# A decoder's linear cross-attention written out tile by tile, with its norm, splits and transposes moved in among the products

### Which function is being tuned?

```python
# x: (2, 512, 512), ctx: (2, 1024, 512), 16 heads of HD = 32, FD = 64 features, float32
x = _layernorm(x + self_attention(x))
q = heads(x, Wq, bq); k = heads(ctx, Wk, bk); v = heads(ctx, Wv, bv)
q_prime = relu(einsum('bhnd,fd->bhnf', q, Wqf))
k_prime = relu(einsum('bhnd,fd->bhnf', k, Wkf)) * mask[:, None, :, None]
kv = einsum('bhnf,bhne->bhfe', k_prime, v)
qkv = einsum('bhmf,bhfe->bhme', q_prime, kv)
qk_sum = einsum('bhmf,bhf->bhm', q_prime, sum(k_prime, axis=2))[..., None]
out = qkv / (qk_sum + 1e-08)
x = _layernorm(x + (out @ Wo.T + bo))      # then the int8 feed-forward part and a last norm
```

### Which lines change?

The norm block behind self-attention goes; its steps are put into the projection block, three tiles ahead of the splits and five between the key projections, and the normed tiles are transposed there. The splitting block goes too: its pieces (the key weights, four context chunks, the value weights, the feature blocks, the query weights) are split in the projection block, three ahead of the products and the others among them. The projections run in the order keys, values, queries, with no hardware loops. In the core, key features of tile t, outer products of tile t-2 and, from tile 8 on, query features of batch 0 stand in turn; the ring of key feature tiles has three places, and all outer products of a batch accumulate side by side in one bank per four head pairs. The numerators follow, with the query features of batch 1 and the transposes of finished tiles among them. The transposing block goes; the weight loads that stood in it start in the core, those of the feed-forward part once the last key features are made.

```diff
-        project_and_norm(c, "cao", None, 0, None, None, last)
...
+        tail = ExitStack()
+        tsb = lambda n, shape, dt=F32: tail.enter_context(nc.sbuf_tensor(f"lx_{n}", shape, dt))
+        Wo = tsb("Wo", [P, DT, D])
+        K = tsb("K", [P, DT * T2])
+        KP = K[:].bitcast(BF16).rearrange("p (a g t) -> p a g t", a=2, g=DT)
         core = ExitStack()
         csb = lambda n, shape, dt=F32: core.enter_context(nc.sbuf_tensor(f"lx_{n}", shape, dt))
+        ffw = c.ffw = FfnWeights(nc, K, tail)
         with core:
...
             Q = csb("Q", [P, 2, DT, T], BF16)
             V = csb("V", [P, CT * HP * VW])
             Vt = V[:].rearrange("p (t h c) -> p t h c", t=CT, h=HP)
...
             BD = csb("BD", [P, 2, 2, HG * FD], BF16)
             proj = ExitStack()
...
                 psb = lambda n, shape, dt=F32: proj.enter_context(nc.sbuf_tensor(f"lx_{n}", shape, dt))
                 C = psb("C", [P, 2, DT, T2], BF16)
                 X = psb("X", [P, 2, DT, T], BF16)
...
+                W = psb("W", [P, 2, 2, DT, D], BF16)
+                project_linear(c, C, X, W, K, KP, Q, V, Vt, BD, FD)
+            linear_core(c, KP, Q, Vt, BD, Wo, FD, HP, VW)
+        ffw.room(tsb)
+        project_and_norm(c, "lxo", c.XT, DT, Wo, c.row("l1x_bo"), last, ffw=ffw)
+def project_linear(c, C, X, W, K, KP, Q, V, Vt, BD, FD):
     nc = c.nc
     st, sb, ps, sem = stage(nc, "lp")
     NK, NQ = T2 // 512, T // 512
...
+    KX, QX = NK * DT, NQ * DT
+    WQ, WK, WV = 0, 0, 1
+    NP = 3 + NK + 1
+    BLOCKS = 2 * HG
+    TURN_AT, SPLIT_X_AT = 6, 7
+    SPLIT_AT = {0: 3, 1: 4, 2: 5, 3: 6}
+    NORM_AT = {3: 5, 4: 6, 5: 7, 6: 8, 7: 9}
     with st:
...
+        stats, mv, std = sb("stats", [P, TT, 6]), sb("mv", [P, TT, 2]), sb("std", [P, TT])
+        bank, pt = ps("bank", [P, 6, D]), ps("t", [P, 2, DT, P])
+        aggregated, root, inverted, normed, turned, x_hi, x_lo = (
+            sem(n) for n in ("aggregated", "root", "inverted", "normed", "turned", "x_hi", "x_lo"))
...
+        stage_k = K[:, 0:DT * D].rearrange("p (k n) -> p k n", k=DT)
+        stage_vq = Q[:].rearrange("p a k t -> p (a k t)").bitcast(F32).rearrange("p (m k n) -> p m k n", m=2, k=DT)
+        stage_c = V[:, 0:DT * T2].rearrange("p (k t) -> p k t", k=DT)
+        stage_b = K[:, DT * T2 - 2 * HG * FD:DT * T2].rearrange("p (m n) -> p m n", m=2)
+        weight = lambda n: c.dram[n].rearrange("(k p) n -> p k n", p=P)
+        csrc = c.dram["ctxT"].rearrange("(k p) t -> p k t", p=P)
...
+        def piece(x):
+            if x == 0:
+                return stage_k, W[:, WK, 0], W[:, WK, 1]
+            if x <= NK:
+                return stage_c[:, :, chunk(x - 1)], C[:, 0, :, chunk(x - 1)], C[:, 1, :, chunk(x - 1)]
+            if x == NK + 2:
+                return stage_b, BD[:, 0], BD[:, 1]
+            m = (WV, WQ)[x // (NP - 1)]
+            return stage_vq[:, m - WQ], W[:, m, 0], W[:, m, 1]
+        def source(x):
+            if x == 0:
+                return weight("l1x_wk")
+            if x <= NK:
+                return csrc[:, :, chunk(x - 1)]
+            return weight(("l1x_wv", "l1x_wq")[x // (NP - 1)])
...
+        @block.sync
+        def _(sp):
+            for x in (*range(NK + 2), NP - 1):
+                sp.dma_start(piece(x)[0], source(x)).then_inc(p_in[x], 16)
+            sp.wait_ge(cleared, 1)
+            for m, n in enumerate(("l1x_wqf", "l1x_wkf")):
+                for j in range(HG):
+                    sp.dma_start(stage_b[j * HD:(j + 1) * HD, m, j * FD:(j + 1) * FD], c.dram[n]).then_inc(p_in[NK + 2], 16)
...
+            def feature(x):
+                if x >= 4:
+                    pe.wait_ge(low, x - 3)
+                if x < KX:
+                    pe.wait_ge(part_lo, 2 + x // DT)
+                else:
+                    pe.wait_ge(part_lo, NP - 1)
+                    pe.wait_ge(x_lo, TT)
+                src, m, n = (C, WK, x // DT) if x < KX else (X, WQ, (x - KX) // DT)
+                g = x % DT
+                part_product(nc, bank[:, x % 4, :], lambda p, k: W[:, m, p, k, g * P:(g + 1) * P],
+                             lambda q, k: src[:, q, k, chunk(n)], DT).then_inc(made, 1)
+            def value(s):
+                pe.wait_ge(part_lo, 2 + NK)
+                if s >= 2:
+                    pe.wait_ge(v_out, s - 1)
+                part_product(nc, bank[:, 4 + s % 2, :], lambda p, k: C[:, p, k, s * P:(s + 1) * P],
+                             lambda q, k: W[:, WV, q, k, :], DT).then_inc(v_ok, 1)
+            def turn(t):
+                pe.wait_ge(normed, t + 1)
+                if t >= 2:
+                    pe.wait_ge(x_lo, t - 1)
+                for f in range(DT):
+                    mm = nc.tensor.transpose(pt[:, t % 2, f, :], c.X[:, t, f * P:(f + 1) * P], c.ident[:])
+                mm.then_inc(turned, 1)
+            for x in range(KX):
+                feature(x)
+                if 0 <= x - TURN_AT < TT:
+                    turn(x - TURN_AT)
+            for s in range(CT):
+                value(s)
+            for x in range(KX, KX + QX):
+                feature(x)
         @block.scalar
         def _(act):
...
+            def root_of(t):
+                act.wait_ge(aggregated, t + 1)
+                nc.scalar.activation(std[:, t:t + 1], mv[:, t, 1:2], ACT.Sqrt, bias=c.eps[:, 0:1]).then_inc(root, 1)
+            def part_high(x):
+                src, hi, lo = piece(x)
+                act.wait_ge(p_in[x], 16 * (BLOCKS if x == NK + 2 else 1))
+                nc.scalar.copy(hi, src).then_inc(part_hi, 1)
+            def x_high(t):
+                act.wait_ge(turned, t + 1)
+                nc.scalar.copy(X[:, 0, :, t * P:(t + 1) * P], pt[:, t % 2]).then_inc(x_hi, 1)
+            def feature_high(x):
+                act.wait_ge(made, x + 1)
+                nc.scalar.activation(dst(0, x), bank[:, x % 4, :], ACT.Identity, bias=bias(x)).then_inc(high, 1)
+            for t in range(3):
+                root_of(t)
+            for x in range(3):
+                part_high(x)
+            for x in range(KX):
+                if 0 <= x - SPLIT_X_AT < TT:
+                    x_high(x - SPLIT_X_AT)
+                feature_high(x)
+                if x in SPLIT_AT:
+                    part_high(SPLIT_AT[x])
+                for t, at in NORM_AT.items():
+                    if at == x:
+                        root_of(t)
+            act.wait_ge(made, KX)
+            part_high(NP - 1)
+            for x in range(KX, KX + QX):
+                feature_high(x)
         @block.vector
         def _(dve):
...
+            V_ = nc.vector
             bv = c.row("l1x_bv").rearrange("p (h c) -> p h c", h=H // 2)
...
+            def measure(t):
+                V_.bn_stats(stats[:, t, :], c.X[:, t, :]).then_inc(measured, 1)
+                dve.wait_ge(measured, t + 1)
+                V_.bn_aggr(mv[:, t, :], stats[:, t, :]).then_inc(aggregated, 1)
+            def finish(t):
+                dve.wait_ge(root, t + 1)
+                V_.reciprocal(std[:, t:t + 1], std[:, t:t + 1]).then_inc(inverted, 1)
+                dve.wait_ge(inverted, t + 1)
+                V_.tensor_scalar(c.X[:, t, :], c.X[:, t, :], mv[:, t, 0:1], std[:, t:t + 1],
+                                 ALU.subtract, ALU.mult).then_inc(normed, 1)
+            def part_low(x):
+                src, hi, lo = piece(x)
+                dve.wait_ge(part_hi, x + 1)
+                V_.tensor_tensor(lo, src, hi, ALU.subtract).then_inc(part_lo, 1)
+            def x_low(t):
+                dve.wait_ge(x_hi, t + 1)
+                V_.tensor_tensor(X[:, 1, :, t * P:(t + 1) * P], pt[:, t % 2], X[:, 0, :, t * P:(t + 1) * P],
+                                 ALU.subtract).then_inc(x_lo, 1)
+            def feature_low(x):
+                dve.wait_ge(high, x + 1)
+                V_.scalar_tensor_tensor(dst(1, x), bank[:, x % 4, :], bias(x), dst(0, x),
+                                        ALU.add, ALU.subtract).then_inc(low, 1)
+            for t in range(3):
+                measure(t)
+            for t in range(3):
+                finish(t)
+            for x in range(3):
+                part_low(x)
+            for x in range(KX):
+                if 0 <= x - SPLIT_X_AT < TT:
+                    x_low(x - SPLIT_X_AT)
+                feature_low(x)
+                if x in SPLIT_AT:
+                    part_low(SPLIT_AT[x])
+                for t, at in NORM_AT.items():
+                    if at == x:
+                        measure(t)
+                        finish(t)
+            part_low(NP - 1)
+            for s in range(CT):
+                dve.wait_ge(v_ok, s + 1)
+                V_.tensor_tensor(Vt[:, s, :, 0:2 * HD], bank[:, 4 + s % 2, :].rearrange("p (h c) -> p h c", h=H // 2), bv,
+                                 ALU.add).then_inc(v_out, 1)
+            for x in range(KX, KX + QX):
+                feature_low(x)
+def linear_core(c, KP, Q, Vt, BD, Wo, FD, HP, VW):
+    nc, ffw = c.nc, c.ffw
```

(186 more changed lines are left out.)

80 lines of the change are left out of this document (2 added, 78 removed).

### What did one profiled run look like?

One profiled execution on the slowest core, in us unless ns is written; L12 is line 12 of the kernel. 1 busy time (PEld: TensorE's weight loads), 2 busy tenths in 40 slices (PEclk: granted clock), 3 DMA queues, 4 the chain that ended last, 5 costly groups with the idle time before them and its releaser, 6 DMA issues. The chain is left out here.

```text
span 2240.5 us, 27747 instructions
## 1 busy us (share of the span) xinstructions
PE 1725.2 (77%) x9206; PEld 874.4 (39%) x9206; DVE 1376.5 (61%) x2692; ACT 1129.1 (50%) x1871; POOL 266.9 (12%) x224
## 2 busy tenths in 40 slices
PE   8986688456666666655756399999997389988998
PEld 4543233223333333342322244545553134774444
DVE  2566487767777777563534678787876432234645
ACT  1775477357777677313535267666775321114411
POOL 0120033300000000111110522121201100001000
PEclk9988798755555555667979599999999789789999
DMA  7477687468989898554773457565753300002001
GB/s 305 152 259 266 215 281 272 118 128 162 161 161 161 161 164 158 131 205 126 181 165 90 126 118 145 100 138 105 145 93 76 118 20 0 1 0 75 1 1 38
DMA packets 541152, 298.24 MB, mean 133 GB/s; under 512 B 465888, under 2 KB 491360, under 8 KB 535776
## 3 DMA queue, kind: packets, MB, share of 16 engines
q1 hardware_dynamic: 535520, 277.65, 50.5%
q0 software_dynamic: 5504, 18.94, 3.0%
HBM read 136.72 MB, written 45.90 MB: 82 GB/s over the span
## 5 line engine op out<-in xcount | busy, mean ns | idle before, releaser
L1154 DVE TENSOR_REDUCE sm_half<-sm_M 128x1 f32<-128x1536 f32 x128 | 224.8, 1756 | 84.8 <-PE sm_M L1111 84.7
L1111 PE MATMUL sm_M<-room 96*128 96x512 bf16 x384 | 184.2, 617 | 117.7 <-ACT sm_count L1180 90.9
L1180 ACT ACTIVATE sm_count<-sm_M,sm_bias,sm_qs 128x1536 int16<-128x1536 f32 x128 | 207.6, 1622 | 0.0
L1180 ACT ACTIVATE sm_count<-sm_F,sm_bias,sm_qs 128x512 int16<-128x512 f32 x128 | 99.5, 777 | 132.7 <-DVE sm_bias L1166 131.2
L1772 PE MATMUL ca_bank<-ca_WH,ca_XH 128*128 128x512 bf16 x384 | 146.8, 382 | 12.2 <-DVE ca_G L1941 12.2
L1129 PEld LDWEIGHTS sm_O<-room,sm_codeT 128*128 128x128 f16 x2048 | 106.6, 112 | 111.0 <-issue 101.7
L1772 PE MATMUL ca_bank<-ca_WH,ca_XL 128*128 128x512 bf16 x384 | 146.7, 382 | 0.0
L1772 PE MATMUL ca_bank<-ca_WL,ca_XH 128*128 128x512 bf16 x384 | 146.7, 382 | 0.0
L1893 ACT ACTIVATE ca_e<-ca_bank,ca_bia,ca_rq 128x128 f32<-128x128 f32 (+3 forms) x128 | 78.7, 615 | 116.0 <-DVE ca_bia L1955 115.3
L1119 PE MATMUL sm_F<-room 96*128 96x512 bf16 x128 | 76.6, 598 | 60.4 <-ACT sm_count L1180 60.4
L2384 PE MATMUL ff_bank<-fw_X,fw_W 128*128 128x512 f16 x512 | 112.7, 383 | 0.0
(11 more groups left out here) (386 smaller groups left out, 3711.4 us busy)
## 6 DMA issues: line engine op xcount, KB each, us to landing
ternary<-room SPq DMA_DIRECT2D x24, 1024.0 KB, 5.0
room<-in_l0f_g SPq DMA_DIRECT2D x8, 2048.0 KB, 10.2
room<-in_l0f_u SPq DMA_DIRECT2D x8, 2048.0 KB, 9.8
room<-in_l0f_d SPq DMA_DIRECT2D x8, 2048.0 KB, 11.0
fx_TW<-ternary SPq DMA_DIRECT2D x4, 3072.0 KB, 10.5
fx_TW<-ternary POOLq DMA_DIRECT2D x24, 512.0 KB, 4.5
room<-key_parts SPq DMA_DIRECT2D x48, 128.0 KB, 2.9
slot_out<-ex_out SPq DMA_DIRECT2D x23, 256.0 KB, 2.2
```

The source lines that it names most:

```text
L1111: mm = nc.tensor.matmul(pM[:, u % 2, q * 512:(q + 1) * 512], QS[:, u * P:(u + 1) * P], keys(u, FEW + q * 512), start=True, stop=True)
L1154: nc.vector.tensor_reduce(half[:, u, 0:1], pM[:, u % 2, :], AX.X, ALU.max).then_inc(m_max, 1)
L1180: nc.scalar.activation(count[:, u % 3, part], src, ACT.Exp, bias=bias[:, u:u + 1], scale=qs[:, u:u + 1], accum_out=esum[:, n, u:u + 1]).th ...
```

### How fast was the old version?

| | before |
|---|---|
| median of 3 runs | 2241.0 us |
| the profiled execution, by itself | 2242.28 us |
| its span in the profile | 2240.5 us |
| TensorE (PE) busy | 1725.2 us (77%) |
| VectorE (DVE) busy | 1376.5 us (61%) |
| ScalarE (ACT) busy | 1129.1 us (50%) |
| mean granted TensorE clock | 0.803 |

### What was expected?

TensorE was taken to set the time where it has work. From 2241 us, 22 us net came off the front and 32 us off the linear core, giving 2187 us, with a range of 2168 to 2208 us.

### Did it help?

Run time went down by 3.0%.

The changed kernel takes 2176.86 us, the median of 4 runs (2171.0 to 2178.07), against 2242.18 us for the kernel before beside it (2236.89 to 2247.17). The ratio is 0.9704, with a 95% interval of 0.9675 to 0.9733: faster by 65 us. The predicted time was 2187 us, with 2168 to 2208 us as the range.

The account below looks back on a forecast made before the run.

Parts of the forecast that it names:

- The front: Norm to first projection product: about 13 us instead of 46, 33 us less; net 22 us less after charges among the key projections.
- The charge of 11 us for what moved among the key projections: Key projections: eight turned tiles take about 7 us of TensorE, and VectorE's extra work there is charged 4 us.
- The eight turned tiles: Among the key projections: turning eight tiles takes about 7 us of TensorE.
- The 4 us for in-order waits of VectorE: Key projections: VectorE gets over 20 us of extra work there, charged at 4 us.
- The core: Linear core with the separate transposing stage: 89 us against 121 us, 32 us less.
- TensorE's sum: Core at full clock: features 19 us, outer products 27, queries 10, numerators 14, turns 6, together 76 us.
- The allowance of 13 us for start, kept sums, gaps and tail: Core: 13 us for start, the wait for the kept sums, gaps and tail, bringing 76 us to 89 us.
- The clock: Core: first outer products ran alone at half clock, 25 records in 5 us against 47; interleaved, counted at full clock.
- What was to stay as it was: After the core: the out projection and the feed-forward stage stay as they are.
- The way to the other side: Core: float32 products keep 0.50 clock, doubling 76 us; key phase held up by VectorE; about 2263 us; slower: chance 0.02.

### Why the prediction held, and where it was off

The main cause: the change removes time in which TensorE stood still or ran at half clock between its groups of products; the trace has 9206 matmul records before and after. With the old core and its transposing block put back alone the kernel took 2209.0 us, against 2176.9 with the whole change and 2241.2 before: of the 65 us some 32 come from the new core and 32 from the new front with its projections, give or take 10 us. The traces of before and after put it at 38 and 28 us: the core shrank from 117.4 to 79.1 us, and front and projections together from 154.3 to 126.8 us.

- **The front, forecast as 46 us down to 13.** Measured 46.7 down to 14.6 us. The step held: two pieces of 1 MB had landed 9.4 us after the first load was issued (8 us were put down), then came one cast of 1.9 us and one subtraction of 2.3 us. With the splits (but for the query weights) all ahead of the products the kernel took 10 us more (2187.3 us), with norm and transposes ahead as well 14 us more (2190.5 us). By the traces, from the last residual add to the core's first product, the old form needed 154.3 us, everything ahead but in one block 144.8, norm among the products 138.0, splits among them too 126.8. So moving the splits is worth 11 us, and moving the norm 7 us by the traces but only 3 by the times, which scatter by 5 us. The first 10 us are a mixture that was not taken apart: the joined block with its early loads, the query weights' split (2.3 us) that moved behind the key products, and 4.1 us that one VectorE subtraction lost in the kernel before while GpSimd worked beside it (shown below).
- **The charge of 11 us for what moved among the key projections** was too high: the projections took 112.2 us instead of 107.6, 4.5 us more. The eight turned tiles were put at 7 us and took 3.5 (0.44 us from the start of one to the product behind it). The 4 us for in-order waits of VectorE were hardly there: TensorE has one gap of 0.4 us in the projections, behind the last split. VectorE was busy for most of the key phase all the same; that four banks of products let TensorE run ahead is the likely reason and was not tested.
- **The core, forecast as 121 us down to 89.** Measured 117.4 down to 79.1 us. TensorE's sum, put at 76 us, was right (79.1 us with 1.7 us of idle time in it), with some luck: its features took 21 us instead of 19 and its turns 3.5 instead of 6. The allowance of 13 us for start, kept sums, gaps and tail was the mis-sized term: it measured about 3 us. The 121 us for the old core were 4 too many, which hid a part of that. Front and core were both forecast too small a gain, hence 65 us where 54 were forecast.
- **The clock, right in size and wrong in reason.** The prediction took the outer products' standing alone for the cause of the half clock, and their mixing with features for the cure. With the order grouped again, eight tiles of features and then 14 us of outer products alone, the kernel took 2176.2 us, no more than mixed, and the granted clock stayed at 1.00. With one wait added to that, so that outer products began only when all eight tiles were made, and on another chip, the kernel took 0.979 of the time of the kernel before (2186.8 against 2233.1 us; the grouped order without the wait 0.970 on its chip), and in its trace the outer products of batch 0 ran at 0.50 for 25.7 us instead of 14 behind a pause of 1.38 us, those of batch 1 at 1.00 behind 0.73 us. With the pauses made 4.0 and 3.4 us long it took 2213.7 us on that same chip and those of both batches ran at 0.50. So standing alone is not enough to bring the clock down, and a pause ahead of a long run of short float32 products can: what the change does for the clock is to let outer products start tile by tile. A pause does not do it every time, as the last paragraph here tells.
- **What the clock was worth.** In the kernel before, batch 0 against batch 1: outer products 25.3 us against 14.3, numerators 11.8 against 7.7, query features 7.9 against 6.1, and 2.5 us at the start of batch 1's features: about 19 of the core's 38 us. Idle time of TensorE between groups fell from 13.2 to 1.7 us, 11.5 more. The transposes took 6.0 us before, partly at half clock, and 3.5 after: 2.5 us. The remaining 5 us are the same products in fewer, closer streams; that part was not isolated.
- **What was to stay as it was did:** out projection and norm 38.4 and 38.8 us, feed-forward part 174.0 and 174.2 us.
- **The way to the other side**, half clock throughout, did not come: each window of 5 us from 1885 to 1965 us shows 1.00. It was a real danger all the same, since two pauses were enough to run the outer products of both batches at half clock.

Why a pause of 1.58 us brought the clock down in batch 0 and not in batch 1 of the same kernel was not settled. In the kernel before the numerators of batch 0 fell to 0.50 behind a pause of 0.85 us; with the old core put back behind the new front they kept 1.00 behind the same pause. So the length of the pause alone does not decide it.

### What carries over to other kernels?

Price idle time of TensorE ahead of small products at more than its length: one pause of 1.4 us was followed by 11 us lost to half clock in a batch of outer products. Where a group needs the results of an earlier one, let it wait for the first tile it uses and not for the last; with that wait alone the grouped order had a core of 80.3 us, where mixing features and outer products had 79.1. Load, split and norm work moves among dense products for little: about 21 us of VectorE's work among the key products cost TensorE no gap here.

### What did the runs show of the hardware?

- The granted clock fell to 0.50 (1.2 GHz) about 2 us after a run of float32 outer products began behind a pause of 1.4 to 1.6 us (in the kernel before, with the old core put back, and with the added wait), and within half a microsecond of its start behind pauses of 4.0 and 3.4 us. It stayed there for the rest of that run, up to 27 us in which TensorE was busy without a gap, and rose to 1.00 (2.4 GHz) 3 to 5 us after bf16 products began again. Without a pause the same run kept 1.00 for 14 us. The Trainium skill, "TensorE: Matmul & The Clock Gate", section "HAM oscillation — how this bites in real kernels", has waits of 3 to 5 us for a transfer between bursts of matmuls bring the clock down; the traces agree for the pauses of 4.0 and 3.4 us, and show it after 1.4 to 1.6 us too. The same page, section "What's actually happening", says that "activity releases the throttle"; here TensorE was busy for 25 us and stayed at 0.50, and the measurement decides.
- The time of the kernel with the added wait scattered: four runs lay between 2175.6 and 2200.2 us, and four without the wait, on another chip, between 2170.2 and 2179.3 us. Whether the half clock came in some of the four and not in others is open, as one of them was traced.
- In the kernel before, one VectorE subtraction of 2048 columns took 6366 ns while GpSimd worked on 4096 columns beside it (7942 ns); the two others like it took 2279 ns. The two overlapped for 4.2 us, and the subtraction took 4.1 us more, on the way to the first projection product. The changed kernel has no such GpSimd work there, and its slowest subtraction of that kind took 2293 ns.

```profile
L2060 POOL TENSOR_TENSOR lx_X<-XT,lx_X 128x4096 bf16<-128x4096 f32 x1 | 7.9, 7942 | 3.2 <-ACT lx_X L2076 3.2
...
L2084 DVE TENSOR_TENSOR lx_W<-lx_K,lx_W x3: 2278/2279/6366, 1782.3 to 1790.8; 128x2048 bf16<-128x2048 f32 x3
```

The second line shows the shortest, the middle and the longest of three in ns, and their first and last start in us.
